# An attention and channel-mixing kernel: the norms on GpSimd, the mixing taken in turns with the steps, and the residual sum by an ACT copy and a POOL sum

### What is the reference?

```python
# attention: 16 heads of 8, causal, rotary embedding on q and k
qkv = einsum('bti,oi->bto', x, W_qkv)           # reshaped to heads, q, k, v
q, k = rope(q), rope(k)
scores = where(causal, einsum('bhqd,bhkd->bhqk', q, k) / sqrt(8), -inf)
o = einsum('bhqk,bhkd->bhqd', softmax(scores), v)
x = layernorm(x + einsum('bti,oi->bto', o, W_out))   # (x - mean) / sqrt(var + 1e-5)

# channel mixing
x_prev = x shifted by one token, zeros first
xr = mu_r * x + (1 - mu_r) * x_prev
xk = mu_k * x + (1 - mu_k) * x_prev
r = sigmoid(xr @ W_r.T)
k_act = square(relu(xk @ W_k.T))
x = layernorm(x + r * (k_act @ W_v.T))
```

### What was edited?

The mixing becomes part of the step loop. From step 30 on (`MIX`) each step holds one "turn": transposes of the batch of this turn, the key and gate matmuls of the one before, the value matmul of the one before that; the loop runs to step 41. Both layer norms are computed on POOL as a chain of small operations that ends in a power of -0.5, and the first normalising is done on POOL two steps after a batch's projection. The sigmoid becomes `0.5 * (1 + tanh(x / 2))`, with W_v scaled by 0.5 once. The residual sum of a batch, one DVE operation from PSUM before, becomes an ACT copy into `o_sum` and a POOL addition, and its statistics are taken by DVE in the middle of the next step. The outputs of batches are normalised half on DVE and half on ACT, in the groups of `TOGETHER`, and stored group by group. The mixing's PSUM tiles are the four halves of the pair banks, one buffer each.

```diff
 FIRST = ("B1", "B0", "A1", "C", "A0")
-STEP = ("B1", "max", "p0", "av0", "p2", "B0", "av1", "p4", "A1", "turn", "C", "p6", "project", "unit",
-        "av3", "av2", "p8", "A0")
+STEP = ("B1", "x1t", "max", "p0", "av0", "p2", "B0", "fk", "av1", "p4", "A1", "fv", "turn", "C", "p6", "fr", "project",
+        "unit", "av3", "av2", "p8", "A0")
+MIX = NN - 2
+LAST = NN + 10
+TOGETHER = ((0, 1), (2, 3), (4, 5), (6,), (7,))
...
-            with sp.Fori(0, B // 2) as i:
+            for i, together in enumerate(TOGETHER):
+                n0, n1 = together[0], together[-1] + 1
                 sp.wait_ge(S["out_ready"], i + 1)
                 sp.wait_ge(S["out_ready_act"], i + 1)
-                sp.wait_ge(S["out_ready_pool"], i + 1)
-                sp.dma_start(out_rows[i], z_all[:, bass.ds(2 * i * NB, 2 * NB), :]).then_inc(S["stored"], 16)
-            sp.wait_ge(S["stored"], 16 * (B // 2))
+                sp.dma_start(out[n0:n1].rearrange("b (i p) d -> p (b i) d", p=128),
+                             z_all[:, n0 * NB:n1 * NB, :]).then_inc(S["stored"], 16)
+            sp.wait_ge(S["stored"], 16 * len(TOGETHER))
...
+            def mix_transposes(n):
+                if n == 0:
+                    pe.wait_ge(S["pair_free"], len(FIRST) * NN)
+                pe.wait_ge(S["x1_ready"], n + 1)
+                after(pe, S["x1t_ready"], n)
+                for j in range(NB):
+                    mm = pe.transpose(ps_x1t[:, 128 * j:128 * j + 128], z_all[:, n * NB + j, :], ident[:, :])
+                mm.then_inc(S["x1_ps"], 1)
+            def mix_k(n):
+                if n == 0:
+                    pe.wait_ge(S["ffn_in"], 16)
+                pe.wait_ge(S["mix_k"], n + 1)
+                after(pe, S["relu_done"], n)
+                pe.matmul(ps_k, ffn_t[:, 1, :], mixed[:, n % 2, 1, :], start=True, stop=True).then_inc(S["fk_ps"], 1)
+            def mix_r(n):
+                pe.wait_ge(S["mix_r"], n + 1)
+                after(pe, S["gate_ready"], n)
+                for j in range(NB):
+                    mm = pe.matmul(ps_r[:, 128 * j:128 * j + 128], mixed[:, n % 2, 0, 128 * j:128 * j + 128],
+                                   ffn_t[:, 0, :], start=True, stop=True)
+                mm.then_inc(S["r_ps"], 1)
+            def mix_v(n):
+                if n == 0:
+                    pe.wait_ge(S["wv_ready"], 1)
+                pe.wait_ge(S["sq_done"], n + 1)
+                after(pe, S["gated_done"], n)
+                for j in range(NB):
+                    mm = pe.matmul(ps_fv[:, 128 * j:128 * j + 128], k_sq[:, n % 2, 128 * j:128 * j + 128],
+                                   ffn_t[:, 2, :], start=True, stop=True)
+                mm.then_inc(S["fv_ps"], 1)
+            for s in range(-2, LAST):
+                turn = s - MIX
                 for what in STEP:
                     if what in FIRST:
                         if s + 2 < NN:
                             first_pass(s + 2, what)
+                    elif what == "x1t":
+                        if 0 <= turn < B:
+                            mix_transposes(turn)
+                    elif what == "fk":
+                        if 0 <= turn - 1 < B:
+                            mix_k(turn - 1)
+                    elif what == "fr":
+                        if 0 <= turn - 1 < B:
+                            mix_r(turn - 1)
+                    elif what == "fv":
+                        if 0 <= turn - 2 < B:
+                            mix_v(turn - 2)
...
+            def mix_copy(n):
+                act.wait_ge(S["x1_ps"], n + 1)
+                after(act, S["mix_r"], n - 1)
+                copy(x1_t[:, n % 2, 1:T + 1], ps_x1t).then_inc(S["x1t_ready"], 1)
+            def mix_scaled(n, a, name):
+                act.wait_ge(S["x1t_ready"], n + 1)
+                after(act, S[name], n)
+                act.activation(scaled[:, a, :], x1_t[:, n % 2, 1:T + 1], ACT.Copy,
+                               scale=mu[:, a:a + 1]).then_inc(S["scaled"], 1)
+            def mix_relu(n):
+                act.wait_ge(S["fk_ps"], n + 1)
+                after(act, S["sq_done"], n - 1)
+                act.activation(k_relu[:, n % 2, :], ps_k, ACT.Relu).then_inc(S["relu_done"], 1)
+            def mix_gate(n):
+                act.wait_ge(S["r_ps"], n + 1)
+                after(act, S["gated_done"], n - 1)
+                act.activation(gate[:, n % 2, :], ps_r, ACT.Tanh, scale=0.5).then_inc(S["gate_ready"], 1)
+            def outputs(i):
+                act.wait_ge(S["norm_ready"], i + 1)
+                for n in TOGETHER[i]:
+                    for j in range(2, NB):
+                        at = n * NB + j
+                        last = act.activation(z_all[:, at, :], z_all[:, at, :], ACT.Identity,
+                                              scale=rstd[:, at:at + 1], bias=shift[:, at:at + 1])
+                last.then_inc(S["out_ready_act"], 1)
+            def batch_kept(bb):
+                act.wait_ge(S["sum_ps"], bb + 1)
+                after(act, S["z_ready"], bb)
+                copy(o_sum[:, :], bank_of("project", bb)[:, :]).then_inc(S["sum_kept"], 1)
+            for s in range(0, LAST):
+                scored, turn = s < NN, s - MIX
+                if turn == -1:
+                    act.wait_ge(S["mu_in"], 32)
+                    act.wait_ge(S["ffn_in"], 16)
+                    act.activation(ffn_t[:, 2, :], ffn_t[:, 2, :], ACT.Copy, scale=0.5).then_inc(S["wv_ready"], 1)
                 if scored:
-                    exps(s, 0, 6)
+                    exps(s, 0, 2)
+                if 0 <= turn < B:
+                    mix_copy(turn)
+                    mix_scaled(turn, 1, "mix_k")
+                if scored:
+                    exps(s, 2, 4)
+                if 0 <= turn - 1 < B:
+                    mix_relu(turn - 1)
+                if scored:
+                    exps(s, 4, 6)
+                if 0 <= turn < B:
+                    mix_scaled(turn, 0, "mix_r")
                 if batch_of(s) is not None:
                     batch_out(batch_of(s))
                 if scored:
                     exps(s, 6, 8)
+                if 0 <= turn - 1 < B:
+                    mix_gate(turn - 1)
                 if s >= 2 and s % 2 == 0 and (s - 2) // 2 < NU:
                     unit_out((s - 2) // 2)
+                if batch_of(s) is not None:
+                    batch_kept(batch_of(s))
...
-            def batch_sum(bb):
-                dve.wait_ge(S["sum_ps"], bb + 1)
-                dve.wait_ge(S["z_in"], 16 * (bb + 1))
-                z = z_all[:, bb * NB:bb * NB + NB, :]
-                dve.tensor_tensor(z, bank_of("project", bb)[:, :].rearrange("p (i d) -> p i d", i=NB), z,
-                                  ALU.add).then_inc(S["z_ready"], 1)
...
+            def mix_input(n, a, name, nth):
+                after(dve, S["r_ps"], n - 1)
+                dve.wait_ge(S["scaled"], 2 * n + nth)
+                dve.scalar_tensor_tensor(out=mixed[:, n % 2, a, :], in0=x1_t[:, n % 2, 0:T],
+                                         scalar=mu_rest[:, a:a + 1], in1=scaled[:, a, :],
+                                         op0=ALU.mult, op1=ALU.add).then_inc(S[name], 1)
+            def mix_gated(n):
+                dve.wait_ge(S["fv_ps"], n + 1)
+                dve.wait_ge(S["gate_ready"], n + 1)
+                after(dve, S["z2_ready"], n)
+                dve.scalar_tensor_tensor(out=gated[:, :], in0=gate[:, n % 2, :], scalar=1.0, in1=ps_fv,
+                                         op0=ALU.add, op1=ALU.mult).then_inc(S["gated_done"], 1)
+            def mix_stats(n):
+                dve.wait_ge(S["z2_ready"], n + 1)
+                for j in range(NB):
+                    dve.bn_stats(stats[:, n * NB + j, :], z_all[:, n * NB + j, :]).then_inc(S["z2_stats"], 1)
+            def outputs(i):
+                dve.wait_ge(S["norm_ready"], i + 1)
+                for n in TOGETHER[i]:
+                    for j in range(2):
+                        at = n * NB + j
+                        last = dve.tensor_scalar(z_all[:, at, :], z_all[:, at, :], mean[:, at:at + 1],
+                                                 rstd[:, at:at + 1], ALU.subtract, ALU.mult)
+                last.then_inc(S["out_ready"], 1)
+            for s in range(-2, LAST):
+                turn = s - MIX
+                if turn == -1:
+                    dve.wait_ge(S["mu_in"], 32)
+                    dve.tensor_scalar(mu_rest[:, :], mu[:, :], -1.0, 1.0, ALU.mult, ALU.add).then_inc(S["mu_ready"], 1)
+                    dve.wait_ge(S["mu_ready"], 1)
+                if 0 <= turn - 3 < B:
+                    mix_stats(turn - 3)
+                for i, together in enumerate(TOGETHER):
+                    if together[-1] == turn - 4:
+                        outputs(i)
...
+                    elif what == "turn":
+                        if batch_of(s - 1) is not None:
+                            batch_stats(batch_of(s - 1))
```

(202 more changed lines are left out.)

57 lines of the change are left out of this document (5 added, 52 removed).

### What did one profiled run look like?

The page is one execution under the profiler, slowest core; times in us unless marked ns, Lnnn a source line. Parts: engine busy times, 40 slices in busy tenths (PEclk is TensorE's granted clock), DMA queues, the critical chain, the costliest instruction groups (busy, mean ns, idle before and its releaser), DMA issues.

```text
span 382.4 us, 8336 instructions
## 1 busy us (share of the span) xinstructions
PE 319.5 (84%) x2832; PEld 183.7 (48%) x2832; DVE 322.1 (84%) x582; ACT 233.1 (61%) x432; POOL 164.5 (43%) x288
## 2 busy tenths in 40 slices
PE   5968757989999999999999999999999884877700
PEld 2534334644556455455555555555555433555500
DVE  2887679888999999999999999999999425699974
ACT  2332310657777677677687687777768764755533
POOL 8654430333353333433443344334433430567633
PEclk9999985599999999999999999999999998899965
DMA  4499982122423422332333323332240100000007
GB/s 149 165 259 351 341 303 68 29 70 70 121 73 77 108 61 63 102 93 59 87 90 82 87 65 78 85 89 65 78 101 18 31 2 1 1 2 0 0 2 219
DMA packets 25848, 35.79 MB, mean 94 GB/s; under 512 B 5328, under 2 KB 15312, under 8 KB 25808
## 3 DMA queue, kind: packets, MB, share of 16 engines
q1 hardware_dynamic: 25808, 35.28, 32.7%
HBM read 22.15 MB, written 12.58 MB: 91 GB/s over the span
## 4 chain that ended last, share of the span: by engine, by line
PE 40%; DVE 28%; SPq 10%; issue 9%; DMA 4%; ACT 4%; POOL 2%; DVEq 1%; POOLq 0%; ACTq 0%
DVE nmax L644 15%; PE ps_av L420 12%; PE single L382 10%; PE pair L348 7%; SPq L225 3%; PE single L446 3%; SPq L226 3%; DVE nmax_t L673 2%; PE pair L335 2%; DMA sin<-in_rope_sin 2%; DVE stats L699 2%; PE pair L300 1%; PE single L429 1%; DMA xt<-in_x_t 1%; SPq L234 1%
## 5 line engine op out<-in xcount | busy, mean ns | idle before, releaser
L545 ACT ACTIVATE probs<-single 128x512 f32<-128x512 f32 x320 | 172.3, 598 | 70.9 <-PE single L382 69.9
L644 DVE TENSOR_REDUCE nmax<-pair 128x8 f32<-128x1024 f32 (+2 forms) x160 | 188.2, 1211 | 11.5 <-PE pair L335 11.4
L891 POOL TENSOR_SCALAR_AFFINE_SELECT probs<-probs 128x512 f32<-128x512 f32 x128 | 79.7, 634 | 141.0 <-ACT probs L545 140.9
L382 PE MATMUL single<-qa,ka 64*128 64x384 f32 (+3 forms) x512 | 88.2, 374 | 4.8 <-DMA qa<-nmax_t 2.4
L420 PE MATMUL ps_av<-probs,vs 128*32 128x512 f32 (+3 forms) x1024 | 89.1, 444 | 0.1
L348 PE MATMUL pair<-ka,qa 62*128 62x512 f32 (+3 forms) x512 | 73.8, 354 | 12.2 <-DVE nmax L644 9.9
L382 PEld LDWEIGHTS single<-qa,ka 64*128 64x128 f32 x512 | 48.2, 191 | 68.8 <-ACT probs L545 59.3
L348 PEld LDWEIGHTS pair<-ka,qa 62*128 62x128 f32 x512 | 47.4, 197 | 19.7 <-DVE nmax L644 13.2
L335 PE MATMUL pair<-of_key,of_query 64*128 64x256 bf16 (+1 forms) x320 | 45.8, 271 | 0.0
L300 PE MATMUL pair<-xt,wqk_t 128*128 128x512 f32 x64 | 33.0, 664 | 11.5 <-DMA xt<-in_x_t 11.4
L861 POOL TENSOR_TENSOR rot<-rot_a,rot_b 128x512 f32<-128x512 f32 x16 | 22.8, 1430 | 19.7 <-DVE rot_b L640 13.7
(11 more groups left out here) (71 smaller groups left out, 293.7 us busy)
## 6 DMA issues: line engine op xcount, KB each, us to landing
ka<-k_rows SPq DMA_DIRECT2D x128, 64.0 KB, 2.6
qa<-q_rows SPq DMA_DIRECT2D x128, 64.0 KB, 2.7
q_rows<-split SPq DMA_DIRECT2D x8, 512.0 KB, 4.1
k_rows<-split SPq DMA_DIRECT2D x8, 512.0 KB, 4.2
xt<-in_x_t SPq DMA_DIRECT2D x8, 256.0 KB, 5.1
k_rows<-split SPq DMA_DIRECT2D x8, 256.0 KB, 4.4
z_all<-in_x SPq DMA_DIRECT2D x8, 256.0 KB, 3.0
out<-z_all SPq DMA_DIRECT2D x4, 512.0 KB, 4.1
```

The costliest lines, as they stand in the source:

```text
L382: return pe.matmul(bank_of("p2", n, t)[:, at:at + T - 128 * j], ka[rows, cc, tok + 128 * j:tok + 128 * j + 128], qa[rows, cc, tok + 128 * ...
L545: act.activation(probs[:, n % 2, t, :], bank_of("p2", n, t)[:, :], ACT.Exp, scale=SCALE).then_inc(S["exp_done"], 1)
L644: return dve.tensor_reduce(dst, src, AX.X, ALU.max, negate=True)
L891: pool.affine_select(out=view, in_=view, compare_op=ALU.is_ge, fill=0.0, base=0, pattern=[[0, view.shape[1]], [1, 128]], channel_multiplie ...
```

### How long did it take before?

| | |
|---|---|
| median of 3 runs | 382.05 us (382.03 to 383.07) |
| the profiled execution | 384.15 us, span of the trace 382.4 us |
| mean granted clock of TensorE | 0.939 of full speed |
| PE busy | 319.5 us (84%) |
| DVE busy | 322.1 us (84%) |
| ACT busy | 233.1 us (61%) |
| POOL busy | 164.5 us (43%) |

### Faster or slower?

The edit cost 13.0% of the run time.

The changed kernel took 432.03 us (median of 4 runs, 431.42 to 432.83) against 382.04 us before on the same chip: a ratio of 1.1304 (95% interval 1.1275 to 1.1334), 50 us slower.

A forecast was written before the change was run, and what follows sets the result against it. DVE's maxima and PE were taken to bound attention, POOL's order the mixing. From 320 us, 5 + 5 + 9 + 16 + 4 + 8, then 8 + 1 + 5, gave 381, less 2 is 379; with some overlap 378 us, range 369 to 388.

The forecast's parts named there:

- first gate product of the mixing: Start of the mixing's gate products: expected near 320 us, the point from which the remaining terms were summed.
- by a microsecond or two, seven times: In attention: POOL's small dependent operations, about 0.22 us each, may stall the next step's maxima; 2 us net gain.
- between the masks: In attention steps: POOL's new chain of small dependent operations, about 0.22 us busy each, nearly twice that with waits.
- DVE gives back 5.5 us for the residual sum: In attention: eight sums of 690 ns leave DVE for ACT and POOL, perhaps 3 us of them on the path.
- The last two attention steps grow by about 4 us for two turns and save about 10: End of attention: two of eight mixing turns start there; ACT and PE are full, costing about 4 us, saving about 10.
- 5 + 5 + 9 + 16 + 4 + 8 us: Behind attention: POOL's order limits turns, about 9 us with outputs, 5 without, nearly 16 for two around batch 7's norm.
- The strongest other side: POOL's small operations take half again as long, stalling every turn and attention's maxima: about 387 us; chance of slower 0.26.

### Why was the prediction wrong?

The forecast was 378 us (369 to 388) and faster; the time was 432.03 us. The main cause is the first layer norm that was moved to POOL: a chain of eight small operations and four normalising ones, over 6 us, stands in POOL's order ahead of the small split of the row maxima that DVE needs for the next step. DVE waited 4.0 us for it once per batch. With this norm left out for six batches the kernel took 398.87 us instead of 432.03 us: 33.2 of the 50 us. The residual sum by an ACT copy and a POOL addition costs another 10.2 us (421.87 us with the sum alone put back on DVE); with both undone the kernel took 388.19 us. Most of the error lies ahead of the first gate product of the mixing: it was forecast near 320 us and started at 360.0 us, and the part from there to the end was forecast at 61 us and took 69.7 us.

- *POOL's new work in attention may stall DVE "by a microsecond or two, seven times", with 2 us of net gain.* This step failed, and by most of the error. The engine and the place of the stall were named rightly, its size was not, and the sum did not carry it: seven stalls of one or two microseconds are 7 to 14 us, yet the forecast booked a gain of 2 us. Normalising on POOL was not priced at all: four operations on 128x128 take 3.2 us (797 ns each), where DVE took 487 ns for one in the mean (a median of 339 ns). The power, priced like any small operation at 0.22 us, takes 1.04 us for 128x4. The stall is 4.0 us, and it is paid again: PE idles and comes back at half clock, and the next step took 8.8 us at a mean granted clock of 0.81 where it had taken 7.6 us at 1.00. With the norm left out four steps took 32.3 us instead of 37.5 us; six times 5.2 us is 31 us.
- *The norm sits "between the masks".* The forecast did not add up what POOL has to do in that one step. The share of 43% on the page of before says nothing about it: in the norm's step POOL had over 9 us to do, and before the change that step took 6.8 us. That the place of the work counts and not only its total is shown by the run with normalising moved one step later, the same work: 418.35 us. That the stall follows the work one for one is shown by leaving out three of four normalising operations: 2.39 us less work, 2.37 us less wait.
- *DVE gives back 5.5 us for the residual sum, perhaps 3 of them on the path.* This failed too. Before, the sum stood where DVE would have waited for PE: it waited 0.83 us behind the sum, and 1.45 us once the sum was gone. Nothing came back, and the POOL addition of 1.28 us, ahead of the same split, brought a wait of 1.56 us.
- *The last two attention steps grow by about 4 us for two turns and save about 10.* They grew by about 6 us (with the norm left out and the sum put back on DVE attention took 251.0 us against 245.0 us before). The 10 us did not appear as such: behind the last exponential the changed kernel needed 73.7 us against 69.9 us.
- *Behind attention POOL's order is the limit: 5 + 5 + 9 + 16 + 4 + 8 us from gate product to gate product, then 14 us.* The mechanism was right and the sum was short by 9 us. The gate products started at 360.0, 368.1, 372.2, 384.7, 388.7, 404.0, 408.0 and 415.8 us, so the terms (16 is for two turns) came out as 8.1 + 4.1 + 12.5 + 19.3 + 4.0 + 7.8, 55.8 us instead of 47, and 13.9 us to the end. The second norm was counted at 3.2 us, and for two batches it took 4.7 us, 1.67 us of it the power; that is 1.5 us in the 12.5 and again in the 19.3. In the 12.5 us POOL also stood waiting for ACT's copy of the last batch's sum; with the sum alone put back on DVE this stretch took 9.6 us. In the first 8.1 us POOL had a first norm to finish, until 365.4 us, before it could take the first gate product. POOL in the changed kernel:

```profile
375.09 1.28 POOL L839 TENSOR_TENSOR z_all<-o_sum,z_all 128x512 f32<-128x512 f32 x1 [3.36 <-ACT o_sum L523]
376.33 1.27 POOL L862 TENSOR_TENSOR z_all<-gated,z_all 128x512 f32<-128x512 f32 x1
377.56 0.21 POOL L826 TENSOR_TENSOR half<-stats 128x8 f32<-128x8 f32 x1
...
379.83 1.67 POOL L833 TENSOR_TENSOR rstd<-var,power 128x8 f32<-128x8 f32 x1
...
382.01 0.25 POOL L870 TENSOR_SCALAR shift<-half 128x8 f32<-128x8 f32 x1 [0.16 <-POOL half L869]
```

  With the chain of the second norm left out, the part behind attention fell from 73.7 to 53.2 us, and the kernel took 413.87 us. So this chain was on the path. The 69.9 us of before hold the second norm's chain, on DVE and ACT, so the 53.2 us cannot be set against them; whether the earlier turns and the table loads that are gone saved time there is not shown.
- *The strongest other side: slow small operations that stall every turn and DVE's maxima, 387 us.* The stall was the right mechanism, at a tenth of its price: 5 us over the time of before, where 50 were measured. Its cause was only in part the one named: in attention seven of the eight small operations took 0.20 to 0.23 us, about as priced, and the time lay in the power and in the four normalising operations.

What stays open: with the norm left out and the sum put back, 388.19 us stand against 381.25 us of before on the same chip. Of these 6.9 us, 6 lie in the last two attention steps; how they split between ACT and PE, which both do more there, was not tried. The prices of the norm and the sum also depend a little on each other: with the norm still in place, putting the sum back returned 0.5 to 1.5 us in four steps, and with the norm left out the last 1.65 us.

### What carries over to other kernels?

Before work goes to an engine with a low busy share, write down that engine's order in the one step that gets the work, with the waits in it, and look at what a faster engine needs next from behind it: here 0.4 us of work, the split, came out 4 us late behind 6.6 us of new work, and taking 2.39 us out of that work shortened the wait by 2.37 us. Price each moved operation from a row of the same form on the new engine; where there is no such row, a range that takes it for the cheapest one of that engine is too narrow. Look also at what the work to be moved stands in: the residual sum of 0.69 us stood in a wait for PE, so moving it away gained nothing.

### What did the hardware show that was not expected?

- POOL took 797 ns for a subtraction and a multiplication with one scalar per partition each on 128x128, yet 899 ns (mean of eight, in the kernel before) for a copy and 637 ns for a mask on 128x512, four times the size. DVE took 429 ns for the same form in the changed kernel, with a median of 342 ns. The Trainium skill ("GPSIMD Engine Reference", Engine selection) says of elementwise work that operations with one input are roughly at line rate on this engine; for this form, at 2.3 times DVE's median, the trace does not agree.
- A power with a tensor of exponents on POOL took 1.04 us for 128x4 and 1.67 us for 128x8, where the other operations of these shapes took 0.20 to 0.25 us. By these two it grows by about 0.16 us for each element of a partition.
- POOL's 58.7 us of added work left DVE's maxima as long as they were (1,209 ns between 100 and 300 us in both kernels), so the lost time there did not come from slower maxima.
- The half clock after a wait did not depend on the wait's length alone. With three of the four normalising operations left out, DVE waited 1.6 us in each of five steady periods, and the next step ran at a mean granted clock of 1.00 in two of them (7.3 us) and of 0.80 to 0.81 in three (8.5 to 8.8 us).
